# An attention kernel with routed feed-forward trees: the set-up and tail rearranged, and the transposed scores' 512-column bias added by VectorE instead of by TensorE

## The chip, the cores and the metric

One Trainium2 chip, all 8 of its cores. The metric is the device time in microseconds of the slowest core, from one launch; the median of several runs counts. Lower is better.

## The reference

The input x has 4 sequences of 512 tokens with 128 channels. With xn = layer norm of x, the result is x + attention(xn) + ffn(xn).

```python
# attention: 16 heads of 8 channels, relative position bias of 32 buckets
scores = einsum('bhqd,bhkd->bhqk', q, k) * D**-0.5 + bias[h, q, k]
out = (softmax(scores) @ v) @ w_proj.T + b_proj

# ffn: four trees (q, k, v, f) of depth 8; each token walks to one of 256 leaves
logit = x . nw[node] + nb[node];  node = 2 * node + 1 + (logit > 0)
h = act(x . w1[leaf] + b1[leaf])          # 16 units of 128
tree(x) = h . w2[leaf] + b2[leaf]
xn = (x - mean) / sqrt(sd + 1e-5)         # its own normalization, "xn2" below
att = softmax(q k^T / sqrt(128)); y = xn + att @ v;  result = y + tree_f(y)
```

So each token gathers its own leaf matrices: a row of w1 and a row of w2, 8.3 and 8.7 KB each, for each tree that it walks.

## The kernel before

Two cores share a sequence: a core has 256 queries and 512 keys. Tokens lie on the 128 partitions in tiles: 2 of queries, 4 of keys. The trees need 12 token tiles: 2 for q, 4 for k, 4 for v (these ten are EARLY_TILES), and 2 for f, which can only be routed when y is known. A tile n needs two gathers of 1.06 MB, `fetch_in` (w1) and `fetch_out` (w2), which GpSimd issues as indirect DMAs (L200); there are four buffers for each kind.

One tile's work, in order: 16 leaf units on VectorE, each a product with the token and a row sum (`leaf_in`, L353; tokens of the early tiles are read from a copy in PSUM, those of f from `y` in SBUF); the activation on ScalarE (L555, or L622 for f); the products with w2, ten units by GpSimd in two halves (L218) and six by ScalarE (`scale`, L550); then 17 identity matmuls on TensorE that sum them in PSUM (`fold_first` L793, `fold_rest` L804, `last_fold` L901), and for early tiles a copy by ScalarE (`fold_out`).

Attention works head by head. `scores(u)` (L730) gives 128 queries x 512 keys of a head, and VectorE adds the bias from `strip` and takes the row maximum (`row_max`, L384); the scores run LEAD = 10 units ahead. The maxima of a group of four heads become extra rows of the queries (`max_rows`, L738 and L740; `max_high`, `max_rest`). Then the scores are made again, transposed, keys on partitions (`scores_t(t)`, L753): half a head for each slot t, 32 of them. For even t the two key tiles lie where the bias varies, and two 256-column identity matmuls of `strip` add it (L757, four instructions for fp32); for odd t one 128-column matmul does (L760), and a constant covers the rest. ScalarE takes the exponent (`exps`, L539; L542 and L543), in two PSUM banks by turns. Every eight slots `values` (L774), `outputs` (L781) and `normalize` (L391, L392) close a group.

`strip` holds each head's bias, 640 columns a partition: the varied middle (310 columns) goes by a small table (L642, L469) to DRAM (L184) and comes back as one transfer (L186, `d_u`), 2.5 MB; the ends, 37 and 293 columns, are constants that GpSimd fills (L227).

All engines follow slots written out by hand. In the loop of slots 0 to 25 (ROUTE_AT), VectorE does row_max(t + 10) and 160 leaf units over 24 slots, TensorE the scores and folds. Then comes the second attention's result, y, the routing of f, slots 26 to 31 and 32 to 39, and the last two tiles.

The set-up orders: SyncE's queue issues x, the one-hot table, the table, constants and the ends of the bias; ScalarE's queue nodes, thresholds, paths, wk and wq. VectorE then does `decide` (compare the logits, L321), `numbers` (L327, indices for the gathers), `keys_rest` (L332), `queries_rest` (L338); TensorE `logits` (L655), `follow` (L664), `numbers` (L676), `keys` (L683) and `queries` (L689).

Of the kernel before, what the change touches and what calls it, by code (L numbers as in the profile page):

```python
# [5 lines left out]
F32 = mybir.dt.float32  # L6
# [3 lines left out]
ALU = mybir.AluOpType  # L10
# [44 lines left out]
LEAF_SLOTS = 24  # L55
# [6 lines left out]
def leaf_units(s):  # L62
    n = EARLY_TILES * LW
    return [divmod(c, LW) for c in range(s * n // LEAF_SLOTS, (s + 1) * n // LEAF_SLOTS)] if s < LEAF_SLOTS else []

# [19 lines left out]
def build(nc, x, wq, wk, wv, wp, bp, table, onehot, far, cf, cb, nw, nb, w1b, w2b, out):  # L85
# [3 lines left out]
    with ctx:  # L89
        def sb(name, shape, dt=F32):  # L90
# [60 lines left out]
        LOGIT = {"q": (0, 1), "k": (5, 6), "v": (5, 6), "f": (7, 5)}  # L151
        PATH = {"q": (3, 4), "k": (2, 4), "v": (2, 4), "f": (7, 5)}
        ID_B = {"q": 7, "k": 7, "v": 7, "f": 6}
        KB, QB, VB = (1, 3), 0, 6
        SB_, ST_B, GB, XB, FB, AB = (0, 1), (2, 3), 4, 5, 6, 7
        YB, YTB, ATB, PRB, RB = (7, 5), 6, 0, 1, (7, 5)

        S = {n: ctx.enter_context(nc.semaphore(n)) for n in (
            "d_x d_c d_cb d_t d_n d_far d_qk d_w d_b d_u d_out tab_ps tab_sb zeroed filled masks rt_in rt_out ln_r "
            "ln_xn ln_xn2 xnT_ps xnTr_ps xnT_sb xnTr_sb xn2T_ps xn2T_sb logit bit path leaf id_ps idx_sb k_ps q_ps v_ps k_high "  # L160
            "q_high k_split q_split v_sb sc mx mxc qa_ps qa_high qa_split st ex pv og_sb tr norm attT_ps attT_sb proj "
            "red hid_ok mul2 scaled fold fold_sb s2 m2 e2 t2 t2c rden2 o2 y_sb yT_ps yT_sb g_act f_fold "
# [7 lines left out]

        def products_before(n):

            return 2 * (n + 1)
# [22 lines left out]
        def _(pool):  # L196
# [50 lines left out]
            for n in range(EARLY_TILES, TILES):  # L247
# [3 lines left out]
                products(n, POOLED // 2, POOLED - POOLED // 2)  # L251

        @block.vector
        def _(dve):
# [55 lines left out]
            dve.wait_ge(S["ln_xn2"], KT)  # L310
# [3 lines left out]
            V.tensor_copy(xn2T[:, NQ:NS], quarter(OTHER_B, 0, KT - QT)).then_inc(S["xn2T_sb"], 1)  # L314

# [14 lines left out]
            def keys_rest(g):  # L330
                dve.wait_ge(S["k_high"], g + 1)
                V.scalar_tensor_tensor(ks[:, g], ks[:, g].bitcast(F32), mk[:, M_LK:M_LK + 1], bank(KB[g % 2]), ALU.mult, ALU.add  # L332
                                       ).then_inc(S["k_split"], 1)
# [675 lines left out]
```

## Time and profile before

| what | us |
|---|---|
| median of 3 runs | 185.83 (185.66 to 187.86) |
| the profiled execution's own time | 187.85 |
| its span on the slowest core (core 4) | 186.0 |
| spans of the eight cores | 179.2 to 186.0 |
| TensorE busy | 152.0 (82%) |
| VectorE busy | 99.9 (54%) |
| ScalarE busy | 69.4 (37%) |
| GpSimd busy | 68.4 (37%) |
| share of TensorE in the chain that ended last | 67% |

The busy times are of the whole span; the stages differ. The chain is followed back from the last instruction, at each step to what released it. Times in the rows below are microseconds from the start of the span on core 4. PE is TensorE's matmuls, PEld its weight loads, DVE VectorE, ACT ScalarE, POOL GpSimd, SPq the queue of SyncE. The granted clock is a share of 2.4 GHz; the two levels are 1.0 and 0.5, and a value between them is a mixture over the stretch. The profiled execution was 2.0 us slower than the median of the runs.

### The profile page before, as it was taken

The numbers are of one execution on the slowest core, as the hardware profiler recorded it, in microseconds if no ns is written. First come the engines' busy times: TensorE is split into PE (matmuls) and PEld (weight loads), VectorE is DVE, ScalarE is ACT, GpSimd is POOL, SyncE is SP. The second block draws the span as 40 slices with busy tenths as digits, with TensorE's granted clock in tenths as the row PEclk, the third lists the DMA queues.
The fourth block names the chain that finished last, engine by engine and source line by source line (L and its number), as shares of the span: only waits on it lengthen the run. The fifth ranks groups of instructions, "written<-read, shape, count | busy, mean of one in ns | idle before, by whom it ended". The sixth has DMA issues, their size and how long they took to land.

```text
span 186.0 us, 2725 instructions; the slowest of 8 cores (179.2 to 186.0 us)
## 1 busy us (share of the span) xinstructions
PE 152.0 (82%) x910; PEld 109.5 (59%) x910; DVE 99.9 (54%) x528; ACT 69.4 (37%) x194; POOL 68.4 (37%) x57
## 2 busy tenths in 40 slices
PE   4098997999999699988799979498799969830895
PEld 0025553455679496967677758276697836510894
DVE  0167466866996559667739448564500043299110
ACT  3037554102364326436125523624741013734500
POOL 3004998750067217747063414013040006105400
PEclk9999999655557999999999999859999999995599
DMA  5817780799999992999845942000000002996000
GB/s 92 230 40 134 169 286 0 248 279 307 308 324 354 326 340 90 280 304 332 286 201 178 285 133 116 0 5 0 2 0 4 0 0 50 309 292 283 4 0 28
DMA packets 7918, 30.77 MB, mean 165 GB/s; under 512 B 944, under 2 KB 4448, under 8 KB 4832
## 3 DMA queue, kind: packets, MB, share of 16 engines
q0 software_dynamic: 3456, 26.05, 43.2%
q1 hardware_dynamic: 3296, 3.17, 6.8%
q10 hardware_dynamic: 1152, 1.38, 3.1%
q8 instruction: 7, 0.11, 0.3%
q14 instruction: 7, 0.06, 0.1%
HBM read 30.44 MB, written 0.16 MB: 164 GB/s over the span
## 4 chain that ended last, share of the span: by engine, by line
PE 67%; DVE 13%; ACT 8%; DMA 8%; issue 3%; SPq 0%; DVEq 0%
PE ps L804 12%; PE ps L793 11%; PE ps L757 8%; PE ps L730 6%; DVE g L353 6%; PE ps L901 5%; DMA tab_s<-in_table 4%; DMA g<-in_w1b,idx 4%; PE ps L760 3%; PE ps L774 3%; PE ps L753 3%; PE ps L655 2%; ACT g L550 2%; DVE ps L384 2%; PE ps L738 2%
## 5 line engine op out<-in xcount | busy, mean ns | idle before, releaser
L218 POOL TENSOR_TENSOR g<-g,act_h 128x640 f32<-128x640 f32 x24 | 29.8, 1261 | 66.2 <-ACT act_h L555 53.1
L353 DVE CUSTOM_DVE_ANT_0 g<-g,ps 128x128 f32<-128x128 f32 x160 | 44.8, 344 | 0.0
L384 DVE CUSTOM_DVE_ANT_0 ps<-ps,strip 128x512 f32<-128x512 f32 x32 | 22.3, 700 | 27.2 <-PE ps L730 27.0
L550 ACT ACTIVATE g<-g,act_h 128x128 f32<-128x128 f32 x72 | 22.2, 392 | 2.9 <-DMA g<-in_w2b,idx 2.8
L757 PE MATMUL ps<-strip,cst 128*128 128x256 f32 x64 | 20.9, 455 | 0.0
L730 PE MATMUL ps<-ks,qs 32*128 32x512 f32 x32 | 19.7, 624 | 0.6 <-DVE maxes L384 0.6
L539 ACT ACTIVATE pt<-ps 128x512 f32<-128x512 f32 x16 | 9.5, 597 | 27.4 <-PE ps L757 27.4
L200 POOL DMA_INDIRECT g<-in_w1b,idx x12 | 11.8, 983 | 19.6 <-DVE idx L327 17.3
L227 POOL TENSOR_SCALAR strip<-far_s 128x592 f32<-128x592 f32 (+1 forms) x2 | 13.8, 6887 | 14.2 <-DVE warm L311 14.2
L753 PE MATMUL ps<-qa,ks 32*128 32x256 f32 x64 | 18.0, 364 | 0.7 <-ACT pt L543 0.4
L353 DVE DVE_READ_ACCUMULATOR2_ANT hid<- 128x1 f32 x192 | 15.9, 83 | 0.0
L793 PE MATMUL ps<-cst,g 128*128 128x128 f32 x84 | 12.5, 307 | 2.8 <-ACT kT L564 2.1
L757 PEld LDWEIGHTS ps<-strip,cst 128*128 128x128 f32 x64 | 12.3, 214 | 3.7 <-issue 0.7
L804 PE MATMUL ps<-cst,g 128*128 128x128 f32 x120 | 14.5, 276 | 0.0
L804 PEld LDWEIGHTS ps<-cst,g 128*128 128x128 f32 x120 | 14.0, 192 | 0.5 <-issue 0.4
L200 POOL DMA_INDIRECT g<-in_w2b,idx x12 | 11.3, 944 | 8.2 <-PE ps L804 5.7
L793 PEld LDWEIGHTS ps<-cst,g 128*128 128x128 f32 x84 | 11.2, 214 | 4.8 <-ACT kT L564 3.0
L730 PEld LDWEIGHTS ps<-ks,qs 32*128 32x128 f32 x32 | 7.2, 226 | 10.7 <-DVE maxes L384 4.8
L353 DVE CUSTOM_DVE_ANT_0 g<-g,y 128x128 f32<-128x128 f32 x32 | 10.8, 410 | 4.3 <-DMA g<-in_w1b,idx 4.3
L753 PEld LDWEIGHTS ps<-qa,ks 32*128 32x128 f32 x64 | 10.8, 210 | 3.4 <-issue 1.4
L542 ACT ACTIVATE pt<-ps 128x128 f32<-128x128 f32 x16 | 4.4, 277 | 22.1 <-PE ps L760 22.1
L793 PE MATMUL ps<-g,cst 128*128 128x128 f32 x56 | 8.6, 315 | 2.1 <-ACT kT L564 1.1
(133 smaller groups left out, 211.4 us busy)
## 6 DMA issues: line engine op xcount, KB each, us to landing
strip<-bias_t SPq DMA_DIRECT2D x1, 2480.0 KB, 15.2
nodes<-in_nw ACTq DMA_DIRECT2D x1, 512.0 KB, 6.4
acc<-in_x SPq DMA_DIRECT2D x1, 256.0 KB, 7.7
wk_s<-in_wk ACTq DMA_DIRECT2D x1, 256.0 KB, 7.4
wq_s<-in_wq ACTq DMA_DIRECT2D x1, 256.0 KB, 8.0
g<-in_w1b,idx POOLq DMA_INDIRECT x12, 10.0
g<-in_w2b,idx POOLq DMA_INDIRECT x12, 11.5
cst<-in_cf SPq DMA_DIRECT2D x1, 130.0 KB, 7.3
```

The costliest lines, as they stand in the source:

```text
L200: pool.indirect_dma_start(out=buf[n % bufs][:], out_offset=None, in_=src[:, :], in_offset=bass.IndirectOffsetOnAxis(ap=idx[:, n:n + 1], ax ...
L218: G.tensor_tensor(w, w, act_h[:, n, first:first + count].unsqueeze(2).to_broadcast([P, count, P]), ALU.mult).then_inc(S["mul2"], 1)
L227: G.tensor_scalar(strip[:, :, first:end], far_s[:, k, :].unsqueeze(2).to_broadcast([P, H, end - first]), -1.0, None, ALU.mult).then_inc(S[ ...
L353: last = V.tensor_tensor_reduce(out=w[:, k, :], in0=w[:, k, :], in1=tokens, scale=1.0, scalar=g1[slot][:, LW * P + k:LW * P + k + 1], op0= ...
L384: V.tensor_tensor_reduce(out=b_, in0=b_, in1=strip[:, h, P * qt:P * qt + NS], scale=1.0, scalar=HIGHEST, op0=ALU.add, op1=ALU.min, accum_o ...
L539: A.activation(p[:, 0:NS], bank(ST_B[0]), ACT.Exp, scale=-1.0).then_inc(S["ex"], 1)
L550: last = A.activation(w, w, ACT.Copy, scale=act_h[:, n, k:k + 1])
L730: T.matmul(bank(SB_[u % 2]), qs[HR * j:HR * j + HR, g, qt * P:(qt + 1) * P], ks[HR * j:HR * j + HR, g, :], start=True, stop=True).then_inc ...
L753: T.matmul(ps[:, b_, i * NQ:(i + 1) * NQ], ks[HR * j:HR * j + HR, g, k * P:(k + 1) * P], qa[HR * j:HR * j + HR, g % 2, :], start=i == 0, s ...
L757: last = T.matmul(ps[:, b_, i * NQ:(i + 1) * NQ], ident, strip[:, head, i * P:i * P + NQ], start=False, stop=i == 1)
L793: T.matmul(quarter(FB, 0), *((w, ident) if t in "kq" else (ident, w)), start=k == LW, stop=False)
L804: last = T.matmul(quarter(FB, 0), *((w, ident) if t in "kq" else (ident, w)), start=False, stop=k == POOLED - 1)
```

## The change

Five parts.

1. *Loads.* ScalarE's queue waits for x before it issues its five loads.
2. *Fill.* The strip's ends are filled by VectorE, in five `tensor_scalar` instructions between `decide("q")` and `keys_rest(0)`; GpSimd fills nothing and goes straight to the gathers. The copy of xn2 into PSUM moves ahead of `decide("q")`.
3. *Set-up's order.* The first ten row maxima are spread between the splits and decisions for k and v on VectorE, with 12 leaf units of tile 0 (BEFORE = 12), and the scores between keys, logits and follows on TensorE. `row_max(0)`, with its wait for `d_u`, stands ahead of `decide("k")`. The banks of keys and queries are no longer reused at once.
4. *Bias.* For even t the two identity matmuls go; VectorE's `add_bias` adds 512 columns of `strip` in place, in PSUM, at the head of the slot, and `exps` waits for it.
5. *Slots and tail.* The other 148 units take 22 slots, the loop ends with slot 23, and slots 24 and 25 follow the routing. The second 8 units of the last tile stand behind slots 32 to 39. The second half of the last two tiles' products goes from GpSimd to VectorE (activations copied to PSUM). ScalarE copies `attT` before `scale` of the first f tile, and TensorE does the projection before the folds, with dummy matmuls (`keep_busy`) ahead of the projection and of each last fold.

```diff
-LEAF_SLOTS = 24
+LEAF_SLOTS = 22
+BEFORE = 12
...
-            pool.wait_ge(S["d_far"], 16)
-            pool.wait_ge(S["masks"], 1)
-            for k, first, end in ((0, 0, NEAR), (1, NEAR_END, SPAN)):
-                G.tensor_scalar(strip[:, :, first:end], far_s[:, k, :].unsqueeze(2).to_broadcast([P, H, end - first]),
-                                -1.0, None, ALU.mult).then_inc(S["filled"], 1)
...
-                products(n, POOLED // 2, POOLED - POOLED // 2)
...
+            def fill(k, first, end, heads, n):
+                V.tensor_scalar(strip[:, heads:heads + n, first:end],
+                                far_s[:, k, heads:heads + n].unsqueeze(2).to_broadcast([P, n, end - first]), -1.0, None, ALU.mult)
...
+            def add_bias(head):
+
+                dve.wait_ge(S["st"], 2 * head + 1)
+                row = strip[:, head, 0:NQ]
+                both = bank(ST_B[0]).rearrange("p (i q) -> p i q", q=NQ)
+                V.tensor_tensor(both, both, bass.AP(tensor=row.tensor, offset=row.offset, ap=[row.ap[0], [P, 2], [1, NQ]]),
+                                ALU.add).then_inc(S["st_sb"], 1)
...
             def slot(t):
+                if t % 2 == 0 and t < HALF_HEADS:
+                    add_bias(t // 2)
...
+            dve.wait_ge(S["d_n"], 32)
+            dve.wait_ge(S["d_far"], 16)
+            decide("q")
+            for heads in (0, 4):
+                fill(1, NEAR_END, SPAN, heads, 4)
+            numbers("q")
+            for heads in (8, 12):
+                fill(1, NEAR_END, SPAN, heads, 4)
+            fill(0, 0, NEAR, 0, H)
+            keys_rest(0)
+            queries_rest(0)
             dve.wait_ge(S["zeroed"], 2)
             dve.wait_ge(S["d_u"], 16)
-            for u in range(LEAD):
+            row_max(0)
+            decide("k")
+            keys_rest(1)
+            row_max(1)
+            row_max(2)
+            keys_rest(2)
+            row_max(3)
+            numbers("k")
+            queries_rest(1)
+            decide("v")
+            row_max(4)
+            leaf_in(0, 0, 4, quarter(XB, 0))
+            keys_rest(3)
+            row_max(5)
+            leaf_in(0, 4, 4, quarter(XB, 0))
+            row_max(6)
+            leaf_in(0, 8, 4, quarter(XB, 0))
+            numbers("v")
+            for u in range(7, LEAD):
                 row_max(u)
...
+            def products(i):
+
+                n = EARLY_TILES + i
+                dve.wait_ge(S["g_act"], i + 1)
+                then(V.tensor_copy(ps[:, HB, i * LW:(i + 1) * LW], act_h[:, n, :]))
...
             for t in range(ROUTE_AT, HALF_HEADS):
                 slot(t)
             leaf_in(EARLY_TILES, 0, LW, y[:, 0, :])
-            leaf_in(EARLY_TILES + 1, 0, LW, y[:, 1, :])
+            leaf_in(EARLY_TILES + 1, 0, LW // 2, y[:, 1, :])
             for t in range(HALF_HEADS, HALF_HEADS + PER_GROUP):
                 slot(t)
+            leaf_in(EARLY_TILES + 1, LW // 2, LW // 2, y[:, 1, :])
+            products(0)
+            products(1)
...
+            act.wait_ge(S["d_x"], 16)
...
-                act.wait_ge(S["st"], t + 1)
+                if half == 0:
+                    act.wait_ge(S["st_sb"], head + 1)
+                else:
+                    act.wait_ge(S["st"], t + 1)
...
-                if half == 0:
-                    for i in range(2):
-                        last = T.matmul(ps[:, b_, i * NQ:(i + 1) * NQ], ident, strip[:, head, i * P:i * P + NQ],
-                                        start=False, stop=i == 1)
...
+            logits("k", xn2T)
+            pe.wait_ge(S["k_split"], 1)
+            keys(1)
+            pe.wait_ge(S["q_split"], 1)
+            scores(0)
+            scores(1)
+            follow("k")
+            scores(2)
+            keys(2)
+            scores(3)
+            numbers("k")
...
+            keep_busy(PRB, 4)
+            pe.wait_ge(S["attT_sb"], 1)
...
             for i in range(QT):
-                pe.wait_ge(S["mul2"], products_before(EARLY_TILES + i) - 1)
+                keep_busy(SB_[0], 4)
+                pe.wait_ge(S["mul2"], 2 * EARLY_TILES + i + 1)
```

By the new numbers of slots, a tile's units are complete at slots 1, 3, 6, 8, 11, 13, 15, 18, 20 and 22 (before: 3, 5, 8, 10, 12, 15, 17, 20, 22 and 24); `fold_first` comes one slot later, `fold_rest` two, `fold_out` three.

## Rows read from the trace of the kernel before

**Rows 1.** Stages: length, busy PE, PE loads, DVE, ACT, POOL; clock; DMA share; GB/s

```profile
42.90:60.70 17.80, 17.80 (x71) 13.24 (x71) 14.49 (x92) 7.68 (x23) 6.91 (x6) 0.57 1.00 323
80.00:100.00 20.00, 16.63 (x112) 13.58 (x111) 13.65 (x82) 8.63 (x28) 9.33 (x9) 1.00 0.75 250
119.80:127.00 7.20, 7.19 (x24) 5.10 (x25) 4.36 (x26) 1.75 (x5) 2.26 (x2) 0.55 0.01 3
...
172.70:186.00 13.30, 11.01 (x76) 10.82 (x76) 1.00 (x3) 2.35 (x8) 2.47 (x2) 0.82 0.04 11
```

**Rows 2.** Chain that ended last: start us, us, what

```profile
43.65 2.00 PE ps L757 x4
...
61.09 1.07 PE ps L757 x4
...
136.12 0.43 PE ps L753 x2
...
137.61 2.23 PE ps L804 x20
...
142.55 1.53 PE ps L872 x12
...
154.22 7.26 DMA g<-in_w1b,idx
...
173.97 5.54 PE ps L901 x34
...
179.96 3.81 PE ps L901 x34
```

**Rows 3.** Set-up in order of time: start us, us, instruction, idle time before

```profile
8.49 0.87 DVE L265 BATCH_NORM_STATS2 bns<-acc 128x6 f32<-128x128 f32 x4 [8.49 <-DMA acc<-in_x]
...
11.26 0.19 ACT L471 ACTIVATE st<-st 128x8 f32<-128x8 f32 x1
...
13.18 0.38 SPq L186 DMA_DIRECT2D strip<-bias_t  x1
...
16.50 13.75 POOL L227 TENSOR_SCALAR strip<-far_s 128x592 f32<-128x592 f32 x2 [14.18 <-DVE warm L311]
...
19.25 0.16 DVE L327 TENSOR_SCALAR idx<-ps 128x2 int32<-128x2 f32 x1 [1.82 <-PE ps L676]
...
30.43 1.15 POOL L200 DMA_INDIRECT g<-in_w1b,idx  x1 [0.18 <-issue]
...
32.69 0.70 DVE L384 CUSTOM_DVE_ANT_0 ps<-ps,strip 128x512 f32<-128x512 f32 x1 [0.48 <-PE ps L730]
```

**Rows 4.** DMA issues by line: count, KB each, us from issue to landing

```profile
strip<-bias_t SPq DMA_DIRECT2D x1, 2480.0 KB, 15.2
...
out<-acc SPq DMA_DIRECT2D x2, 64.0 KB, 1.5
```

**Rows 5.** Packets of SyncE's queue, from 21 to 23 and 25 to 27 us

```profile
q1 hardware_dynamic: 172, 0.21, 76.4%
...
q1 hardware_dynamic: 563, 0.69, 100.0%
```

**Rows 6.** VectorE by form: shapes, count, busy us and mean ns, idle before

```profile
L353 DVE CUSTOM_DVE_ANT_0 g<-g,ps 128x128 f32<-128x128 f32 x160 | 44.8, 344 | 0.0
L384 DVE CUSTOM_DVE_ANT_0 ps<-ps,strip 128x512 f32<-128x512 f32 x32 | 22.3, 700 | 27.2 <-PE ps L730 27.0
...
L373 DVE COPY ps<-xn 128x512 f32<-128x512 f32 x1 | 0.7, 687 | 0.0
```

**Rows 7.** Groups of instructions on the page: product of POOL, exponent of ACT

```profile
L218 POOL TENSOR_TENSOR g<-g,act_h 128x640 f32<-128x640 f32 x24 | 29.8, 1261 | 66.2 <-ACT act_h L555 53.1
...
L539 ACT ACTIVATE pt<-ps 128x512 f32<-128x512 f32 x16 | 9.5, 597 | 27.4 <-PE ps L757 27.4
```

**Rows 8.** End of the kernel in order of time

```profile
169.16 1.34 DVE L353 CUSTOM_DVE_ANT_0 g<-g,y 128x128 f32<-128x128 f32 x1
...
172.75 0.58 PE L895 MATMUL ps<-cst,att 128*128 128x128 f32 x1 [7.72 <-DVE att L392]
```

More of the change, by code:

```diff
@@ L680, in keys @@
             def keys(g):
-                if g >= 2:
-                    pe.wait_ge(S["k_split"], g - 1)
-                T.matmul(bank(KB[g % 2]), wk_s[:, g, :], xnT[:], start=True, stop=True).then_inc(S["k_ps"], 1)
+                T.matmul(bank(KB[g]), wk_s[:, g, :], xnT[:], start=True, stop=True).then_inc(S["k_ps"], 1)
             def queries(pair):
-                if pair:
-                    pe.wait_ge(S["q_split"], pair)
                 for i in range(2):
-                    last = T.matmul(bank(QB)[:, i * NQ:(i + 1) * NQ], wq_s[:, 2 * pair + i, :], xnTr[:], start=True, stop=True)
+                    last = T.matmul(bank(QB[pair])[:, i * NQ:(i + 1) * NQ], wq_s[:, 2 * pair + i, :], xnTr[:], start=True, stop=True)
                 last.then_inc(S["q_ps"], 1)
@@ L714, in _ @@
             queries(0)
-            keys(1)
-            logits("k", xn2T)
-            keys(2)
-            queries(1)
-            follow("k")
-            logits("v", xn2T)
-            numbers("k")
-            keys(3)
-            follow("v")
             def scores(u):
@@ L845, in slot @@
                     fold_first(FOLD_FIRST[t])
-            pe.wait_ge(S["k_split"], NG)
+            logits("k", xn2T)
[9 more added lines that the diff above has]
+            numbers("k")
+            pe.wait_ge(S["k_split"], 2)
+            queries(1)
+            logits("v", xn2T)
+            scores(4)
+            pe.wait_ge(S["k_split"], 3)
+            keys(3)
+            scores(5)
+            follow("v")
+            scores(6)
+            numbers("v")
             pe.wait_ge(S["q_split"], 2)
-            scores(0)
-            numbers("v")
-            scores(1)
             pe.wait_ge(S["d_w"], 16 * 3)
-            pe.wait_ge(S["bit"], 6)
             for i in range(KT):
@@ L902, in last_fold @@
                 return ins
+            keep_busy(PRB, 4)
+            pe.wait_ge(S["attT_sb"], 1)
+            for q in range(QT):
+                last = T.matmul(quarter(PRB, q), attT[:, q * P:(q + 1) * P], wp_s[:], start=True, stop=True)
+            last.then_inc(S["proj"], 1)
             for i in range(QT):
-                pe.wait_ge(S["mul2"], products_before(EARLY_TILES + i) - 1)
+                keep_busy(SB_[0], 4)
+                pe.wait_ge(S["mul2"], 2 * EARLY_TILES + i + 1)
                 last_fold(i, [LW] + list(range(POOLED // 2)))
-                pe.wait_ge(S["mul2"], products_before(EARLY_TILES + i))
+                pe.wait_ge(S["mul1"], i + 1)
                 last_fold(i, range(POOLED // 2, POOLED))
@@ L910, in _ @@
                 last_fold(i, range(POOLED, LW)).then_inc(S["f_fold"], 1)
-                if i == 0:
-                    pe.wait_ge(S["attT_sb"], 1)
-                    for q in range(QT):
-                        last = T.matmul(quarter(PRB, q), attT[:, q * P:(q + 1) * P], wp_s[:], start=True, stop=True)
-                    last.then_inc(S["proj"], 1)
 def bucket_of(distance):
```

78 lines of the change are left out of this document (34 added, 44 removed).

## The prediction

> **What bounds the kernel now.** I read the stages first [rows 1], then the chain that ended last [rows 2], then the set-up in order of time [rows 3], and last the single prices. The stage rows show TensorE (PE) busy for all 17.8 us from 42.9 to 60.7, at a granted clock of 0.57, so mostly at the lower of its two levels (1.2 GHz, not 2.4), and for 16.6 of 20 us from 80 to 100 at full clock [rows 1]. So the main loop hangs on PE, with small gaps in it. The reader should see in the chain that one pair of identity matmuls of the bias (L757) costs 2.00 us at the low level and 1.07 at the high one [rows 2]. VectorE (DVE) is busy for 14.5 of 17.8 and 13.7 of 20 us in the same stretches [rows 1]: it has room, but not much. Set-up ends at 42.9, where the first transposed scores start. The loop of 26 slots runs from there to 142.55, routing for tree f takes to 154.2, and the rest, 31.8 us, is the wait for the gather (7.3), DVE's leaf units, and the folds on PE (5.5 and 3.8 us) [rows 2].
>
> **Set-up.** Before: x lands at 8.5, ScalarE's (ACT) square root starts at 11.3 behind the copy of the bias table, the strip's transfer is issued at 13.2, the indices of q are out at 19.3, but the first gather goes at 30.4 because GpSimd (POOL) fills the strip's ends from 16.5 for 13.8 us. DVE's first row maximum starts at 32.7 [rows 3]. After: ACT holds its five loads until x is there. 64 KB alone land in 1.5 us [rows 4], x is 256 KB, so I take x at about 4.5, 4 us sooner (bounds 0 and 5). ACT then spends some 2.5 us on its five issues before it copies the table (estimate: half a microsecond each), which the tables' own landing and matmul hide. So the strip is issued at about 9.5 and the indices of q are ready at 15.5. Holding the five loads costs nothing as long as nodes and weights land before 11.5 and 15; I take it so.
>
> The fill on DVE: 2 x 16 x (37 + 293)/2 = 5,280 elements a partition in five instructions. A 512-column copy takes 687 ns [rows 6], 1.34 ns an element with its fixed part, so the bounds are 7.1 us and half of that; I take 6.2, since four of the five are over 1,100 long and spread the fixed part. The fill lies ahead of `keys_rest(0)`. The decision for q comes about 1.8 us before its indices, at 13.5; with the moved copy of xn2 (0.7), the fill and two splits of 0.7, DVE arrives at `row_max(0)` at 21.8, if the strip is there. The Trainium skill (VectorE: DVE Perf Modes, the perf-mode tier table) has fp32 tensor_scalar from SBUF to SBUF at twice the rate; by it the fill is about 3.5 us and DVE arrives at 19, and no row here shows such a rate. It would not change the sum, because the strip comes later than either.
>
> The strip needs 15.2 us from issue to landing [rows 4]: 9.5 + 15.2 = 24.7 with nothing new beside it. But POOL is now free and issues q's four gathers from about 16.7. The strip's queue moves 563 packets in 2 us when alone and 172 in 2 us beside other loads [rows 5]: it suffers from company. I take 27 for its landing (bounds 22 and 35).
>
> Everything behind `row_max(0)` on DVE now waits for that landing: decisions for k and v, `keys_rest` 1 to 3, `queries_rest(1)`, ten row maxima and 12 leaf units, and with them PE's `follow`, `keys` and `logits` and POOL's gathers for k. By DVE's prices: ten row maxima of 0.75 = 7.5, four splits and four half decisions of 0.7 = 5.6, 12 units of 44.8/160 = 0.28 = 3.4 [rows 6], 0.3 for indices, 3.5 for `max_rows(0)` on PE and its splits, and 1.2 for waits on PE: 21.5 us, against 10.2 from `row_max(0)` to 42.9 before [rows 3]. So the loop starts at 27 + 21.5 = 48.5 instead of 42.9: **+5.6 us** (bounds: 22 + 21, the same as before; 35 + 25, +17). The gathers for k go out some 8 us behind the landing, at 35, where the fifth gather went before too, so nothing comes of that.
>
> **Main loop.** PE loses twelve L757 pairs: three at 2.00 and nine at 1.07 = 15.6 us. Slots 24 and 25 move behind the routing: from 136.12 to 142.55, less a fold of 2.23 that stays, 4.2 us [rows 2]. In sum 19.8 off PE's queue. It is not all gained. DVE gets twelve additions of 512 columns at 0.70 each, as the row maximum costs [rows 6] (it too reads PSUM and strip; bounds 0.62 back to back and 0.75), 8.4 us. In the first six slots DVE was busy for 14.5 of 17.8 us [rows 1]; three additions make 16.6, and the removal of 6 us from PE meets DVE's queue at once: I count 1.5 there. The other nine pairs and two slots are 13.8. Against them I charge 0.7 us for each even slot in which `exps` now waits for DVE and PE for `fold_out` behind it (three by the new slot tables: 4, 14 and 16) = 2.1, and 1 for DVE's queue. **Loop -12.2 us** (1.5 + 13.8 - 2.1 - 1; bounds -4 and -18). One fold lies earlier, which moves work and removes none.
>
> **Routing and tail.** Routing is unchanged (11.7). Behind it slots 24 to 31 run in the shade of the 7.3 us gather: four even slots go PE, DVE, ACT, at 0.43 + 0.7 + 0.6 [rows 2, 6, 7] with some 0.2 between them before the bank is free, and two banks overlap, some 2.4 us a head, 9.6 in all, so DVE's leaf units start about 1 us late: +1. At the end the second 8 units of the last tile now stand behind `normalize(3)`, so attention's last transposes (which started at 172.75, after all units [rows 8]), `attT` and the projection move ahead of the folds. Half of the products go from POOL to DVE: POOL's second product (1.26 us [rows 7]) leaves the chain, DVE pays about 0.75 a tile, reading activations from PSUM. One unit beside POOL's products took 1.34 us instead of 0.34 [rows 8, 6]. The Trainium skill (SBUF — State Buffer, Who interferes with whom) says that a DVE instruction with two SBUF inputs blocks against a GpSimd one that reads SBUF; the trace agrees, and the new forms, with one input in PSUM, would be free of it. The first fold ran for 5.5 us, mostly at the low clock, and the projection and 3.8 us of fold came behind it [rows 2, 1]. Now most of the first fold is done before the last products, and dummy matmuls go ahead of it: DVE's units, stall and normalization end at 172.7, its two products at 174.2, the rest of the first fold (2.5) and four dummies (0.4 to 0.9) at about 176.6, the last fold (3.8) at 180.4, against 183.8. **Tail -3.4 + 1 = -2.4 us** (bounds 0 and -5).
>
> **Sum.** 5.6 - 12.2 - 2.4 = -9.0 us. The profiled execution had a span of 186.0 and a time of 187.85 with 1.85 around it; it becomes 178.9. It was 2.0 above the median of the runs (185.83), and on that scale the forecast is 176.8, a ratio of 0.95. About 2% is what a measurement of this kernel can tell from no change, so 182.1 and 189.5 are the borders.
>
> **Rivals.**
> (a) The strip comes late (chance 0.2). With q's gathers, 4.3 MB, beside the second half of the strip, its packets take turns with packets of 8.3 KB, seven times its own. It lands at 35, the loop starts at about 57 (+14 instead of +5.6): 185.3, no change. For it: 172 against 563 packets [rows 5], and DMA was full (share 1.00) when gathers ran [rows 1]. Against it: half of the strip is moved before the gathers start. Price and point: it costs one for one from 27 on. The Trainium skill (DMA: Bandwidth & Descriptors, Queues, rings and completion order) says that each engine goes round between its queues packet by packet, which is this rival; the rows on company agree in direction.
> (b) The clock (0.12), the one that ends slower. From 80 to 100 PE was busy 83% and kept 2.4 GHz; after a wait of PE it ran at 0.55 for 7.2 us [rows 1]. The new loop holds about 63 us of PE work at full clock in some 87, 72%, so it could sit at 1.2 GHz for long. Each microsecond of work done at the low level costs one more. Break-even with the 9 us gained is 9 us of such work beyond that of before; from 13 on it is slower. With 16, as if four tiles' folds of 4 us ran at the low level: 176.8 + 16 = 193.
> (c) The additions do nothing for the time (0.06): PE, relieved, only waits for DVE and ACT. Then the loop gives 4: 185.
> (d) All goes well (0.1): the strip lands by 22, the loop gives 16: 176.8 - 5.6 - 4 = 167.
> The forecast's own case has 0.52 and spans 172 to 182.
>
> **Range and chances.** 168 to 187 leaves out the best of (d) and most of (b). Faster by over 2%: 0.52 + 0.1 less a little = 0.6. Within 2%: (a) and (c) = 0.25. Slower: (b) with a late strip = 0.15.
>
> **What would show it.** `row_max(0)` should start at 24 to 30, and DVE's idle time before it should be put down to the strip's transfer; if it starts at 22 the strip term was wrong for the better, at 33 or more it is (a). The first transposed scores should start near 48. The loop's 24 slots should take 87 us with PE at about 72% and a clock near 1; a clock of 0.8 or less is (b). ACT's first `exps` half should wait for DVE, by less than 1.5 us. The tail from the gather of f to the end should be 29.4 us. The forecast falls if set-up takes over 55 us or the loop over 92.

## The result, and the profile after it

The change made the kernel slower: 208.48 us (208.38 to 209.1) against 186.7 us for the kernel before on the same chip, a ratio of 1.116 with an interval of 1.106 to 1.127. In some executions of any of these kernels the cores of one die run slower; the ratios leave those executions out, the medians do not, and the profiled execution of the kernel before (187.85 us) was such a one. The profiled execution's slowest core is core 4 in both kernels; its span went from 186.0 to 206.4 us.

Milestones of core 4, us from the start of the span:

| | before | after | difference of the stage | forecast |
|---|---|---|---|---|
| `row_max(0)` starts | 32.7 | 39.1 | | 27 |
| first transposed scores | 42.9 | 62.8 | set-up +19.9 | +5.6 |
| end of the loop | 142.5 | 159.6 | loop -2.9 | -12.2 |
| first gather of tree f issued | 154.2 | 171.3 | routing 0 | 0 |
| end | 186.0 | 206.4 | tail +3.3 | -2.4 |

The set-up of core 4 in order of time, after (these rows answer to [rows 3]):

```profile
4.26 0.87 DVE L255 BATCH_NORM_STATS2 bns<-acc 128x6 f32<-128x128 f32 x4 [4.26 <-DMA acc<-in_x]
...
7.18 0.33 SPq L181 DMA_DIRECT2D bias_t<-pt  x1
12.50 0.38 SPq L183 DMA_DIRECT2D strip<-bias_t  x1
...
13.87 1.44 DVE L310 TENSOR_SCALAR strip<-far_s 128x1172 f32<-128x1172 f32 x2
15.77 0.16 DVE L324 TENSOR_SCALAR idx<-ps 128x2 int32<-128x2 f32 x1 [0.47 <-PE ps L712]
15.85 2.02 DVE L310 TENSOR_SCALAR strip<-far_s 128x1172 f32<-128x1172 f32 x3
...
16.22 1.38 POOL L197 DMA_INDIRECT g<-in_w1b,idx  x1 [13.89 <-DVE idx L324]
...
39.14 0.70 DVE L364 CUSTOM_DVE_ANT_0 ps<-ps,strip 128x512 f32<-128x512 f32 x1 [19.97 <-DMA strip<-bias_t]
```

x is there at 4.26 and the indices of q at 15.8, as forecast. The whole fill took 1.44 + 2.02 = 3.5 us, so DVE was ready at 19.1. Then it stood still for 19.97 us, and the row names what ended that: the strip's transfer. It was issued 3 us later than forecast, and it took 26.5 us, where [rows 4] had 15.2. The packets of the queues while it ran, in the stretches from 20 to 25, 25 to 30 and 30 to 35 us:

```profile
q1 hardware_dynamic: 545, 0.68, 54.7%
q0 software_dynamic: 97, 0.79, 43.8%
...
q0 software_dynamic: 187, 1.41, 77.8%
q1 hardware_dynamic: 187, 0.23, 21.3%
...
q0 software_dynamic: 199, 1.48, 84.3%
q1 hardware_dynamic: 200, 0.25, 19.4%
```

q1 is the strip, q0 the gathers. Once the gathers run, each side gets the same number of packets, 187 and 187, 199 and 200; but a packet of a gather carries some 7.5 KB and one of the strip 1.24 KB, so the strip gets a fifth of the time (21.3%) and a seventh of the bytes. The Trainium skill (DMA: Bandwidth & Descriptors, Queues, rings and completion order) has an engine go round between its queues by packets; the counts agree.

Stages of core 4 after (columns as in [rows 1]):

```profile
0.00:19.10 19.10, 14.81 (x50) 6.45 (x51) 12.52 (x47) 8.44 (x17) 4.11 (x9) 1.00 0.59 148
19.10:39.10 20.00, 1.72 (x5) 0.48 (x3) 0.07 (x1) 0.69 (x1) 1.88 (x2) 0.62 0.91 297
39.10:62.80 23.70, 19.19 (x58) 9.08 (x59) 16.11 (x55) 6.00 (x13) 3.76 (x4) 0.64 0.54 149
62.80:80.00 17.20, 12.40 (x75) 10.75 (x76) 14.61 (x82) 7.46 (x24) 7.84 (x7) 0.74 0.51 171
80.00:100.00 20.00, 17.29 (x130) 14.28 (x130) 14.22 (x83) 7.86 (x26) 8.78 (x8) 0.83 0.88 271
...
62.80:159.60 96.80, 75.81 (x497) 62.72 (x497) 65.11 (x362) 41.43 (x129) 36.27 (x32) 0.83 0.46 144
```

The reader should see three things. From 19.1 to 39.1 every engine is nearly idle: none is busy for more than 1.9 of the 20 us. Behind that PE works at a mean granted clock of 0.64, a mixture of its two levels, and mostly the lower (1.2 GHz). And PE's busy time in the loop is 75.8 us where it was 89.3 before (42.90 to 142.55), 13.5 less, while the loop is only 2.9 us shorter: the work was taken off PE and the time did not follow. Parts of the chain that ended last:

```profile
7.18 5.30 DMA bias_t<-pt
12.50 26.52 DMA strip<-bias_t
...
75.53 0.71 DVE ps L373
76.26 0.60 ACT pt L575
77.08 1.83 PE ps L812 x14
79.76 2.23 PE ps L823 x20
82.49 0.71 DVE ps L373
83.23 0.60 ACT pt L575
...
173.05 4.04 another core or an unknown queue
...
195.64 3.79 PE ps L936 x34
199.44 0.86 PE ps L672 x4
200.30 3.81 PE ps L936 x34
```

The pattern addition (L373), `exps` (L575), folds (L812, L823) repeats through the loop: DVE and ACT stand between two pieces of PE's work. In the tail there is a wait of 4 us that no engine of the core ends, and both last folds run whole, one after the other, at the high clock.

### The profile page after: what moved, and what is told of

The parts are those of the page before. It is cut to its first block, busy times and chain, and to the rows that moved or that the text cites. A ratio compares the mean times of both kernels' runs of the same rounds, so it can differ in the third digit from the quotient of the medians.

```text
span 206.4 us, 2638 instructions; the slowest of 8 cores (200.5 to 206.4 us)
## 1 busy us (share of the span) xinstructions
PE 146.5 (71%) x855; PEld 104.7 (51%) x858; DVE 113.1 (55%) x553; ACT 69.1 (33%) x194; POOL 52.3 (25%) x53
## 4 chain that ended last, share of the span: by engine, by line
PE 49%; DVE 17%; DMA 17%; ACT 9%; issue 3%; another core or an unknown queue 2%; ACTq 1%; DVEq 0%
DMA strip<-bias_t 13%; PE ps L823 11%; PE ps L812 11%; DVE g L350 7%; ACT g L586 4%; PE ps L753 4%; DVE ps L373 4%; PE ps L936 4%; DMA bias_t<-pt 3%; PE ps L776 2%; DVE ps L364 2%; PE ps L779 2%; PE ps L793 2%; PE ps L691 2%
## 5 line engine op out<-in xcount | busy, mean ns | idle before, releaser
L215 POOL TENSOR_TENSOR g<-g,act_h 128x640 f32<-128x640 f32 x22 | 27.2, 1257 | 72.8 <-ACT act_h L591 55.5
L373 DVE TENSOR_TENSOR ps<-ps,strip 128x512 f32<-128x512 f32 x16 | 11.2, 699 | 20.4 <-PE ps L776 16.1
L812 PE MATMUL ps<-cst,g 128*128 128x128 f32 x84 | 14.9, 347 | 8.3 <-ACT g L586 2.8
L753 PE MATMUL ps<-ks,qs 32*128 32x512 f32 x32 | 18.3, 578 | 1.6 <-DVE maxes L364 1.6
L700 PE MATMUL ps<-bits,cbt 128*128 128x256 bf16 (+1 forms) x15 | 3.7, 374 | 22.0 <-DVE bits L318 21.8
L575 ACT ACTIVATE pt<-ps 128x512 f32<-128x512 f32 x16 | 9.5, 596 | 28.1 <-DVE ps L373 28.0
L812 PEld LDWEIGHTS ps<-cst,g 128*128 128x128 f32 x84 | 13.6, 252 | 9.9 <-ACT qT L598 3.3
L823 PE MATMUL ps<-cst,g 128*128 128x128 f32 x120 | 14.9, 280 | 0.0
L823 PEld LDWEIGHTS ps<-cst,g 128*128 128x128 f32 x120 | 14.2, 196 | 0.4 <-issue 0.2
L700 PEld LDWEIGHTS ps<-bits,cbt 128*128 128x128 bf16 x16 | 1.4, 106 | 23.8 <-DVE bits L318 21.5
L753 PEld LDWEIGHTS ps<-ks,qs 32*128 32x128 f32 x32 | 6.7, 211 | 13.2 <-issue 8.3
L524 ACT ACTIVATE leafT<-ps,cst 128x256 bf16<-128x256 f32 (+1 forms) x8 | 4.3, 578 | 27.1 <-PE ps L700 27.1
L672 PE MATMUL ps<-idle 128*128 128x512 bf16 x28 | 10.7, 527 | 1.6 <-POOL idle L218 1.3
## 6 DMA issues: line engine op xcount, KB each, us to landing
strip<-bias_t SPq DMA_DIRECT2D x1, 2480.0 KB, 26.5
```

Of the source, the lines that this page charges most:

```text
L215: G.tensor_tensor(w, w, act_h[:, n, first:first + count].unsqueeze(2).to_broadcast([P, count, P]), ALU.mult).then_inc(S["mul2"], 1)
L373: V.tensor_tensor(both, both, bass.AP(tensor=row.tensor, offset=row.offset, ap=[row.ap[0], [P, 2], [1, NQ]]), ALU.add).then_inc(S["st_sb"], 1)
L575: A.activation(p[:, 0:NS], bank(ST_B[0]), ACT.Exp, scale=-1.0).then_inc(S["ex"], 1)
L672: T.matmul(bank(b_), idle[:, 0:P], idle[:], start=True, stop=True)
L753: T.matmul(bank(SB_[u % 2]), qs[HR * j:HR * j + HR, g, qt * P:(qt + 1) * P], ks[HR * j:HR * j + HR, g, :], start=True, stop=True).then_inc ...
L812: T.matmul(quarter(FB, 0), *((w, ident) if t in "kq" else (ident, w)), start=k == LW, stop=False)
```

## The experiments

Four causes were on the table: the gathers beside the strip's transfer, the order of the set-up, the additions, and the two slots moved behind the routing. All ratios are to the kernel before.

**e1, gathers held.** The changed kernel; GpSimd waits for the strip before q's gathers.

```diff
+            pool.wait_ge(S["d_u"], 16)
             for n in range(4):
                 fetch_in(n)
                 fetch_out(n)
```

> The changed kernel, but GpSimd waits for the strip (d_u) before its first gather. Theory A (the four early gathers of q take the strip's turns on the DMA engines): without them the strip lands some 15 us after its issue at 12.5, so at 27 to 29 instead of 39, the first row maximum and the start of the loop move by the same 10 to 12 us, and the time falls from 208.5 to about 197. Rival (the strip is slow of itself, by its late small write or the wait for x): it still lands after 36 and the time stays within 2 us of 208.5.

194.63 us, 1.041 [1.034, 1.048]; 13.9 us less than the changed kernel. The transfer took 12.5 us instead of 26.5; GpSimd's and DVE's rows:

```profile
25.95 1.12 POOL L197 DMA_INDIRECT g<-in_w1b,idx  x1 [23.63 <-DMA strip<-bias_t]
...
25.80 0.70 DVE L365 CUSTOM_DVE_ANT_0 ps<-ps,strip 128x512 f32<-128x512 f32 x1 [7.14 <-DMA strip<-bias_t]
```

`row_max(0)` moved from 39.1 to 25.8 and the loop's start from 62.8 to 49.9: 13 us, one for one. The later gathers cost nothing visible. The theory held, and the gain was larger than its 10 to 12 us. So contention with the gathers is shown as the largest part of the loss, and it is not all of it: with `row_max(0)` sooner than in the kernel before (25.8 against 32.7) the loop still starts 7 us later.

**e12, the other order with free gathers.** The kernel before with x first and the fill on DVE; gathers not held, order of work as before.

```diff
-            pool.wait_ge(S["d_far"], 16)
-            pool.wait_ge(S["masks"], 1)
...
+            act.wait_ge(S["d_x"], 16)
             act.dma_start(nodes[:], nw).then_inc(S["d_n"], 16)
```

> The kernel before with x first and the fill on VectorE, and q's gathers not held: they leave beside the strip's transfer, as in the change, but in the order of work of before, with the decisions for k and v and keys_rest ahead of row_max(0). Theory: the gathers' packets take every other turn, the strip lands some 11 us later than the 26.3 of the held kernel, at 36 to 39, and row_max(0) starts there; since the other work is done by then the loop starts 11 to 12 us behind it, at 48 to 50 (62.8 in the changed kernel, where 23.7 us of work stood behind the strip); the time is 190 to 193. Rival: the late strip of the changed kernel came from its other loads and issues; then it lands by 30 and the time is 183 to 185.

201.87 us, 1.083 [1.073, 1.093]: worse than either theory had it. The strip's row among the DMA issues, and the set-up in order of time, on core 6, the slowest:

```profile
strip<-bias_t SPq DMA_DIRECT2D x1, 2480.0 KB, 37.5
```

```profile
23.92 0.94 POOL L200 DMA_INDIRECT g<-in_w1b,idx  x1 [3.77 <-DVE idx L322]
...
49.20 0.70 DVE L389 CUSTOM_DVE_ANT_0 ps<-ps,strip 128x512 f32<-128x512 f32 x1 [21.66 <-DMA strip<-bias_t]
```

Here the decisions for k do not stand behind the strip, so k's four gathers (from 23.9) join q's four, and the strip takes 37.5 us. On core 3 of the same execution `row_max(0)` started at 28.7, with the gathers issued at nearly the same times. Less of its strip was left when the gathers' packets came, from 20 us on: 319 packets of the strip's queue against 853 on core 6. So it is the part of the strip still to be moved at that time that comes late, and a core that is ahead by then escapes. The set-up of the kernel before was protected by its slow fill on GpSimd, which kept the gathers back until 30.4 [rows 3].

**e5, x first alone**, and **e6, the set-up done in the order of before**: x first, fill on DVE, gathers held.

```diff
+            act.wait_ge(S["d_x"], 16)
             act.dma_start(nodes[:], nw).then_inc(S["d_n"], 16)
```

e6 besides:

```diff
+            pool.wait_ge(S["d_u"], 16)
...
+            for heads in (8, 12):
+                fill(1, NEAR_END, SPAN, heads, 4)
+            fill(0, 0, NEAR, 0, H)
```

> The kernel before with ScalarE's wait for x ahead of its five loads, nothing else. In the changed kernel x landed at 4.2 instead of 8.5, and the small write of the bias table took 5.3 us instead of 1.8. Theory: set-up hangs on x and GpSimd's fill, so the loop starts 4 us sooner, near 39, and the time is 183. Rival: the late weights or the later strip (it would land at 27 or 28) take it back: 186 to 187.

> The kernel before with x first and the fill on VectorE, but the order of VectorE's set-up kept (row_max(0) behind keys_rest(3)) and GpSimd's first gather held until the strip has landed. Theory (what cost 20 us in the changed kernel is the contention and the place of the wait, not the fill): row_max(0) at about 28 to 30, loop from 39 to 40, time 183 or less. Rival (the 3.5 us of fill on VectorE's chain eat what x first gives): 186 to 187.

e5: 183.73 us, 0.980 [0.974, 0.986]; `row_max(0)` at 28.4, the loop at 38.6. e6: 182.85 us, 0.977 [0.971, 0.982]; 28.0 and 39.5. Most of what the new set-up gives here comes from one wait on ScalarE's queue. What the fill on DVE and the held gathers add, 0.9 us, is within the two intervals. In neither kernel does the strip set the pace any more: in e6 it has landed at 26.4, when GpSimd's wait for it ends, and `row_max(0)` comes behind the decisions for k and v. In e6 the loop starts 11.5 us behind `row_max(0)`, in the changed kernel 23.7.

**e2, the changed kernel with the identity matmuls back**, and **e3, the kernel before with the additions alone.** e2 is the reverse of this on the changed kernel:

```diff
-                    for i in range(2):
-                        last = T.matmul(ps[:, b_, i * NQ:(i + 1) * NQ], ident, strip[:, head, i * P:i * P + NQ],
-                                        start=False, stop=i == 1)
...
+                if t % 2 == 0 and t < HALF_HEADS:
+                    add_bias(t // 2)
```

> The changed kernel with the identity matmuls of the 512-column bias back on TensorE and no addition on VectorE. Theory A (TensorE, relieved of the pairs, is busy less and falls to the low clock, which eats the gain): within 4 us of 208.5, the granted clock of the loop goes up from 0.83 towards 0.9 or more, and the loop is at most 4 us longer. Rival (the additions save TensorE's 16 us less small waits, as forecast): 208.5 + 10 to 14, about 220, with the clock as it was.

> The kernel before with only the bias part of the change: VectorE adds the 512 columns, the matmul pairs are gone. Forecast's term: twelve or thirteen pairs of 1.07 to 2.00 us less about 3 of waits, so 186.7 - 9 to 12 = 175 to 178. Rival (lower clock and waits on VectorE eat it): 183 to 188, with the loop's granted clock under 0.9 where it was 1.0 from 60 to 116 us.

e2: 204.26 us, 1.094 [1.086, 1.102], 4.2 below the changed kernel; its loop 94.5 us against 96.8, at a granted clock of 0.92 against 0.83. e3: 190.42 us, 1.021 [1.014, 1.028]; its loop 101.4 us against 99.7. The additions, made to take work off the engine that is busiest, lose some 4 us in both kernels.

**e7, is it the clock?** e3 with two bf16 dummy matmuls in each early even slot, and a wait ahead of the loop for the bank that they write.

```diff
+                if t % 2 == 0 and t < SCORES2_AT:
+                    keep_busy(AB, DUMMIES)
```

> The kernel before with the additions on VectorE (e3_before_bias) and, at the head of each even slot below 19, two bf16 dummy matmuls of 512 columns on a free bank, 0.43 us at full clock. Theory (clock): with less work TensorE fell to 1.2 GHz, and dummies hold the clock: granted clock of the loop above 0.9, loop at most 96 us where it was 101.4, time 183 to 186. Rival (the chain PE, VectorE, ScalarE sets the pace, the clock only follows): the loop stays 101 or grows, time 190 or more.

190.89 us, 1.018 [1.012, 1.024]: nothing gained. The loop took 101.4 us as in e3, and its granted clock rose only from 0.82 to 0.85. That is what the rival forecast, but the theory asked for over 0.9: the dummies did not restore the clock, so this run alone does not separate the clock from the waits. It shows that the waits did not shrink: the idle time before the first part of the folds is 7.3 us in both.

**e9, the place of `fold_out`**, and **e13, the same move without the additions.** ScalarE runs its slot in order: `exps(t)`, then, in the slots that have one, `scale` (six copies, 1.85 us), then `fold_out(n)`. Three of the nine `fold_out` (slots 8, 15 and 20) share their slot with a `scale`. TensorE can't start the folds of the next tile before `fold_out(n)` has emptied their bank. In e9 (on e3) and e13 (on the kernel before) it goes ahead of `exps`, and so of `scale` too; the two were not tried apart.

```diff
+                if t in FOLD_OUT:
+                    fold_out(FOLD_OUT[t])
                 if t < HALF_HEADS:
                     exps(t)
...
-                if t in FOLD_OUT:
-                    fold_out(FOLD_OUT[t])
```

> The kernel before with the bias added by VectorE, and ScalarE's fold_out moved ahead of exps in its slot. Theory of the chain: the gain of the removed matmuls is lost because TensorE waits for fold_out (7.6 us of waits before the folds of the early tiles between 62 and 142 us, 4.9 in the kernel before), and fold_out stood behind an exps that now waits for VectorE. With it ahead, those waits fall below 5 us and the time from 190.4 to 187 or less. Rival, the clock and the round trip PE, DVE, ACT for the scores' banks set the loop: waits only change their name, time 189.5 to 191.5.

> The kernel before with fold_out ahead of exps in ScalarE's slot and nothing else; the bias by identity matmuls. Theory: the place of fold_out hurts mainly where exps waits for VectorE's addition (8 us, 190.4 to 182.5); here TensorE's waits before the early tiles' folds were only 4.9 us between 62 and 142 us, so the time is 183 to 185 and the additions are then worth 1 to 2 us. Rival: fold_out's place costs both kernels the same 8 us: 178 to 180, and the additions still lose 2 to 3 us.

e9: 182.47 us, 0.976 [0.968, 0.985], 8.0 us below e3. e13: 181.81 us, 0.970 [0.966, 0.974], 5.6 us below the kernel before. The row of the first part of the folds for the tiles of q and k (the idle time ahead of it stands last) in the kernel before, e3, e9 and e13:

```profile
L793 PE MATMUL ps<-cst,g 128*128 128x128 f32 x84 | 12.5, 307 | 2.8 <-ACT kT L564 2.1
```

```profile
L802 PE MATMUL ps<-cst,g 128*128 128x128 f32 x84 | 14.0, 332 | 7.3 <-ACT kT L577 3.2
```

```profile
L802 PE MATMUL ps<-cst,g 128*128 128x128 f32 x84 | 13.8, 330 | 4.9 <-ACT g L563 4.7
```

```profile
L793 PE MATMUL ps<-cst,g 128*128 128x128 f32 x84 | 11.7, 295 | 0.3 <-issue 0.3
```

The tiles of v have a row of their own, here that of the kernel before:

```profile
L793 PE MATMUL ps<-g,cst 128*128 128x128 f32 x56 | 8.6, 315 | 2.1 <-ACT kT L564 1.1
```

Its idle time was 2.1 us, 2.9 in e3, and none in e9 and e13. With the additions the idle time before these folds rose from 4.9 (2.8 + 2.1) to 10.2 us. Moving `fold_out` takes the waits for it (L577) away in e9; what stays there is a wait for `scale` (L563). From the first transposed scores to the indices of f, 112.7 us became 105.1 (e9), 7.6 less, of which these waits are 5.3; 110.9 became 104.0 (e13), 6.9 less, of which they are 4.6. Of the rest PE's busy time has 2 us in either. Both theories of e13 missed: the place cost the kernel before more than its 4.9 us of waits let expect, and less than the kernel with the additions. With it mended, the additions are worth nothing: 182.5 against 181.8.

Why nothing, when 52 matmuls are gone from that way (656 in e13, 604 in e9)? They are 13 pairs, 16.7 us at the prices of [rows 2] (an estimate: three at 2.00 and ten at 1.07). PE's busy time fell by only 9.5 us, from 96.6 to 87.1, at a mean granted clock of 0.85 instead of 0.90. PE's idle time rose by 10.6, from 7.4 to 18.0. So of the pairs 7.2 us came back as slower work and the rest as idle time.

**e14 and e17, the additions on the best kernel.** e10 (below) plus the additions for all heads (e14), or for heads 4 to 15 alone (e17).

```diff
+                if head < ADD_FROM:
+                    return
                 dve.wait_ge(S["st"], 2 * head + 1)
```

> The best kernel so far (x first, fill on VectorE, held gathers, new tail, fold_out ahead of exps; 175.3 us) with the bias added by VectorE. Theory: TensorE is the bound again once fold_out is out of the way (busy 88% there), so that taking the identity matmuls off it gives 1 to 3 us: 172.5 to 174.5. Rival: the additions cost on VectorE and in the round trip what they save: 175 to 178.

> The best kernel with the bias of heads 0 to 3 by identity matmuls and that of heads 4 to 15 by VectorE. Theory: the additions lose where VectorE is the bound, in the first slots (18.0 of 20 us busy), and gain behind them, where TensorE is: 173 to 174.5 us. Rival: every even slot pays its round trip and the granted clock falls with TensorE's idle time wherever the additions stand: 175 to 177, no gain over 175.3.

e14: 176.55 us, 0.941 [0.934, 0.948]. e17: 179.2 us, 0.947 [0.939, 0.955]; the executions behind that ratio took 176.3 to 178.7 us, its rival had 175 to 177. e10 itself has 0.943 [0.935, 0.950]. None is told from another, and in both the theory of a gain failed. From the first transposed scores, the first 20 us and the whole way to the indices of f, in e10, e14 and e17:

```profile
37.60:57.60 20.00, 19.22 (x76) 14.08 (x76) 16.23 (x101) 8.78 (x26) 7.82 (x7) 0.62 0.99 326
37.60:141.85 104.25, 97.21 (x656) 77.23 (x656) 62.99 (x379) 44.46 (x135) 36.21 (x32) 0.89 0.55 181
```

```profile
38.00:58.00 20.00, 12.54 (x61) 10.13 (x61) 17.91 (x101) 8.59 (x26) 7.82 (x7) 0.61 1.00 334
38.00:143.10 105.10, 87.22 (x604) 70.14 (x604) 70.71 (x392) 44.14 (x135) 36.20 (x32) 0.84 0.54 180
```

```profile
39.80:59.80 20.00, 19.21 (x85) 14.21 (x86) 16.79 (x106) 8.91 (x27) 7.84 (x7) 0.70 0.95 295
39.80:144.90 105.10, 93.66 (x619) 74.22 (x620) 68.25 (x388) 44.40 (x135) 36.27 (x32) 0.84 0.53 167
```

In the first 20 us TensorE has 6.7 us less to do in e14 and comes just as far (61 matmuls against 76, and the bias of four heads is 16 of them): relieving it brought nothing there, although it had been busy for 19.2 of 20. What bounds that stretch instead stays open: with the additions VectorE is busy for 17.9 of 20, and the DMA share is 0.95 to 1.00 in all three, so it can be VectorE's new work or the gathers; neither was tried alone. Behind them, nine pairs at 1.07 us [rows 2] should take 9.6 us off it. Its busy time went from 78.0 (97.21 - 19.22) to 74.7, 3.3 less, and its idle time from 6.3 to 10.4. The other 6.3 us came back as slower work: the mean granted clock of that stretch fell from 0.96 to 0.90. The same 128 matmuls of `values` show it, in e10 and e14:

```profile
L793 PE MATMUL ps<-pt,v 128*32 128x256 f32 x128 | 7.7, 382 | 0.8 <-ACT pt L562 0.8
```

```profile
L802 PE MATMUL ps<-pt,v 128*32 128x256 f32 x128 | 11.2, 508 | 0.8 <-ACT pt L575 0.8
```

e17 speaks against DVE's crowding in the first slots as the whole cause: with the identity matmuls there, the way is the same 105.1 us.

**e15, the changed kernel with `fold_out` first; e11, e1 with slots 24 and 25 back ahead of the routing; e16, all three repairs.**

```diff
-ROUTE_AT = LEAF_SLOTS + 2
+ROUTE_AT = LEAF_SLOTS + 4
```

> The changed kernel with fold_out ahead of exps and nothing else. Theory: 8 us less, as on the kernel before with the additions: 199.5 to 202. Rival: its loop, with more idle time and a lower clock, hangs on something else: 204 to 208.

> The changed kernel with q's gathers held until the strip has landed and slots 24 and 25 back ahead of the routing (the loop has 26 slots again). Theory: slots 24 to 31 with additions do not fit in the shade of f's gather and delay VectorE's leaf units by 4 us, so that slots 24 and 25 cost the tail 3.5 us and give the loop 4: taking them back leaves the time within 1 us of 194.6 and shortens the tail from 35 to 32. Rival: they fit, and the units were late for another cause (VectorE's 4 us of idle time that no engine of the core ends): the tail stays at 35 and the time rises to 197 to 199.

> The changed kernel with the three repairs together: q's gathers held until the strip has landed, fold_out ahead of exps, slots 24 and 25 back ahead of the routing. Theory: 193.8 less 7: 185.5 to 188; the rest above the best kernel is the order of the set-up, where 23.7 us of work stand behind the strip's landing instead of 11.5. Rival: the repairs overlap and only 3 us come: 190 to 192.

e15: 200.94 us, 7.5 below the changed kernel, as forecast. e11: 193.84 us against 194.63, but its four runs lay between 191.78 and 195.39, so it has no verdict. In its profiled execution, the fastest, the tail, from the indices of f to the end, fell from 36.9 to 31.1 us against e1, and the way before it grew from 105.9 to 108.4. The 36.9 hold a wait of 4.2 us that only three cores of e1 have (see the last section). From the gather of f to the end, the five other cores of e1 took 30.7 to 33.6 us (median 31.5), these three 36.3 to 36.5, and the cores of e11 27.6 to 30.6 (median 28.4). So the moved slots cost the tail some 3 us on a core without the wait, about what the loop gained, and some 5 more where the wait stands. e16: 186.96 us, 1.002 [0.995, 1.008]. What separates e16 from e14 (176.55) is the set-up's order: the ways from the first transposed scores to the indices of f are equal (105.7 and 105.1) and so are the tails (31.0 and 30.4), but the loop starts at 49.1 instead of 38.0.

**e4, the new tail on the kernel before**, and **e10, the best version**: e6 with the new tail and `fold_out` first, bias by identity matmuls.

```diff
-            leaf_in(EARLY_TILES + 1, 0, LW, y[:, 1, :])
+            leaf_in(EARLY_TILES + 1, 0, LW // 2, y[:, 1, :])
...
+            leaf_in(EARLY_TILES + 1, LW // 2, LW // 2, y[:, 1, :])
+            products(0)
+            products(1)
```

> The kernel before with only the tail's part of the change: the last tile's leaf units split around the last attention group, half of the last products on VectorE, projection and dummy matmuls ahead of the folds. Forecast's term: the tail is 3.4 us shorter, 183.3. Rival (the dummies and the serial chain of products give it back): within 1 us of 186.7.

> The kernel before with x first, the fill on VectorE, q's gathers held until the strip has landed, the new tail, and fold_out ahead of exps; bias by identity matmuls as before. If the parts add up, 182.85 - 1.3 (the new tail alone) and up to -1 for fold_out: 180.5 to 181.8. Rival: the new tail gives nothing on top, and fold_out's earlier place delays the exponents that TensorE waits for: 182.5 to 184.

e4: 0.993 [0.989, 0.997], 0.7% of gain, some 1.3 us; neither the forecast's 3.4 nor nothing. e10: 175.33 us, 0.943 [0.935, 0.950]: 5.7% faster than the kernel before and 16% than the changed one. It beat its expectation by 5 us; `fold_out`'s move alone, 5.6 in e13, was worth more than the 1 us counted for it.

**e8, the unknown wait of the tail.** e1 with 24 tiny copies on DVE ahead of `row_max(0)`, to shift its code.

```diff
+            for k in range(24):
+                V.tensor_copy(y[:, 0, k:k + 1], cst[:, k:k + 1])
```

> e1_hold with 24 one-column copies on VectorE in its idle time ahead of row_max(0), which move the point at which VectorE's instruction stream needs its next block. Theory (the 4.1 us gap of VectorE in the tail, put down to an unknown queue, is an instruction fetch behind the four gathers): the gap is gone from the tail and the time falls by 2 to 4 us from 194.6. Rival (the gap belongs to the work there): it stays, and the time is 194 to 195.

Its runs lay between 194.35 and 208.15 us and give no verdict. In its profile the wait was on cores 5, 6 and 7, in e1 on 4, 5 and 7.

## Why the prediction was wrong

The forecast was 176.8 us, 168 to 187; the time was 208.5. Rival (a) had the right mechanism for the set-up, at too small a price.

*Set-up, +5.6 forecast, +19.9 measured.* The step that failed is the landing of the strip. First, "the strip is issued at about 9.5": it was issued at 12.5. The small write of the table, `bias_t`, takes 5.3 us where it took 1.8, because the five loads that now wait for x run beside it: in e5, which has that wait alone, it takes 4.6 to 5.7 us on the eight cores, in the kernel before 1.5 to 2.1. The passage "Holding the five loads costs nothing" looked at when they land and not at whom they meet. Second, "I take 27 for its landing (bounds 22 and 35)": it landed at 39, outside its bounds. [rows 5] could not give the price. Its 172 packets in 2 us are 86 in 1 us; beside the gathers it was 37 to 40, less than half of that. And in those 2 us the other loads had only 5.3% of the DMA engines' time, and the strip's own packets 76.4%, so the row does not show what company costs. e1 shows it: 13 us for the landing and 13.9 for the time.

The work behind `row_max(0)` was 23.7 us for a forecast of 21.5, so that term was nearly right. e14 and e16 bear out the price of the new order: the loop starts 11 us later with it; the forecast had it, as 21.5 against 10.2. The point "it costs one for one from 27 on" held. The term for the fill was too high, 6.2 against 3.5. The Trainium skill (VectorE: DVE Perf Modes, the perf-mode tier table) had it, and the trace agrees; it changed nothing, as said, because the strip was last.

*Loop, -12.2 forecast, -2.9 measured.* The step that failed is the overlap: that of the 19.8 us taken off PE's queue all but small charges (2.1 for `exps` and `fold_out`, 1 for DVE's queue, and the first three pairs counted at 1.5) would be gained. The additions, forecast at about -8, were +2.3 by e2. The charge for `fold_out` was about right in size: its place cost 5.6 us without the additions already (e13) and 8.0 with them (e9), 2.4 more, where the forecast had 2.1. (The slot tables have five even slots with a `fold_out`, 4, 6, 14, 16 and 18, not three.) What had no term is what e9 and e13 show: 7.2 us of the removed pairs come back through the granted clock, and PE's idle time grows by 10.6. The clock was rival (b): 0.83 in the loop where the forecast had "near 1". Rival (c), at 0.06, came closest: it had the loop give 4, and it gave 2.9. With `fold_out` moved the additions are worth nothing (e13 and e9, e10 and e14). The two slots, forecast at -4.2, gave 2.5 by e11.

*Routing, 0 forecast.* Right.

*Tail, -2.4 forecast, +3.3 measured.* "DVE's leaf units start about 1 us late", 8.3 us behind the gather's issue: on four of the eight cores they start at 8.3 to 8.4, so the step itself was right, but on the three with the wait of 4 us, core 4 among them, at 11.7 to 11.9. The forecast had no term for that wait, and its cause stays open. From the gather to the end these three took 35.1 to 36.5 us and the other five 30.9 to 33.5, so the forecast of 29.4 missed without it too. The step that failed there is "most of the first fold is done before the last products". In PE's program the projection stands ahead of the folds: `attT`'s transposes (L930) come at 191.1, the projection at 194.0, and only then both folds, 3.8 us each with dummies of 0.86 ahead of either. The end of this tail in the after kernel:

```profile
183.04 0.34 DVE L350 CUSTOM_DVE_ANT_0 g<-g,y 128x128 f32<-128x128 f32 x1
...
188.77 1.33 DVE L350 CUSTOM_DVE_ANT_0 g<-g,y 128x128 f32<-128x128 f32 x1
...
193.35 0.82 DVE L470 TENSOR_TENSOR g<-g,ps 128x640 f32<-128x640 f32 x1
```

The half product took 0.82 us, as forecast (0.75), and the unit beside GpSimd's product is still 1.33 us: one GpSimd half stays per tile. Right in size was the second fold at the high clock, 3.8 us; the new tail alone (e4) gave 1.3 us for a forecast of 3.4.

Putting the causes in order, by medians: 208.5, gathers held 194.6, `fold_out` first and the slots back 187.0, the set-up in the order of before (with its slot tables) 176.6, identity matmuls 175.3. The last step is within the intervals of e14 and e10.

## What to carry to other kernels

A transfer that a whole stage waits for must be put ahead of bulk gathers in time, not only in the program: here a freed GpSimd started them 14 us sooner and that cost 13.9 us, until one wait gave the strip its engines back. Keep work that does not need the transfer ahead of the wait for it. Before work is moved off the busiest engine, look at what it waits for and through which in-order engine; here one ScalarE copy behind an exponent and, in three slots, behind six other copies was worth 5.6 us, and the pairs of matmuls taken off TensorE were worth nothing.

## What was unexpected of the hardware

- Two queues shared the DMA engines packet for packet (187 and 187), though the packets of one were six times as large, so a strip in rows of 1.24 KB moved a sixth of the bytes of its company (0.23 against 1.41 MB).
- A 27 KB write took 3.9 to 6.7 us beside some 1 MB of loads and 1.5 to 2.2 without them, over all cores of all profiles.
- A fill of 1,172 fp32 elements from a broadcast value took VectorE about 0.75 us, twice the rate of its 512-column copy into PSUM (0.69).
- TensorE was busy for 19.2 of 20 us by the profile, and relieving it of 6.7 us, at the price of additions on VectorE, brought the kernel no further.
- In all four kernels with the additions and slots 24 and 25 behind the routing (after, e1, e8, e15) three of the eight cores show a wait of VectorE of 4.0 to 4.3 us that ends by nothing on the core, and none of the other profiles has one of that length (e7 has one of 2.6 us, on another line). On core 4 of the changed kernel one packet of an instruction queue (q8) moved at that time, from 173 to 177 us, beside 108 packets of gathers:

```profile
177.11 0.70 DVE L373 TENSOR_TENSOR ps<-ps,strip 128x512 f32<-128x512 f32 x1 [4.06 <-remote]
```

```profile
q0 software_dynamic: 108, 0.89, 71.7%
q8 instruction: 1, 0.02, 1.4%
```

That the engine waited for its own instructions behind the gathers fits this, but it was not shown: such a packet moves within 4 us behind the issue of f's gather on all eight cores, those without the wait too.
